# Moving squares to VectorE, two PSUM banks, and one output DMA for four in a fused RWKV and feed-forward kernel

## The chip, the cores and the metric

The kernel runs on all 8 cores of one Trainium2 chip, each core on one of 8 sequences, with no exchange between them. The metric is the device time in microseconds of the slowest core. Each core has TensorE (PE, with its weight loads shown as PEld), VectorE (DVE), ScalarE (ACT), GpSimd (POOL) and SyncE (SP); SP, ACT and POOL also issue DMAs. PSUM has 8 banks of 128 x 512 fp32; this kernel uses all of them: psA, psB, psO0 to psO3, and two for transposes.

## The reference

For each sequence of 4096 rows of width 1024 (cut to what matters):

```python
xn = ln(x);  xp = shift(xn)                       # one row later
k, v = mix(xn, xp) @ Wk, mix(xn, xp) @ Wv
r = sigmoid(mix(xn, xp) @ Wr)
u = x + (r * wkv(k, v)) @ Wo                      # wkv: a scan over the rows
yn = ln(u);  yp = shift(yn)
kk = square(relu((0.5 * yn + 0.5 * yp) @ Wfk))    # 1024 -> 4096
y = u + sigmoid(yn @ Wfr) * (kk @ Wfv)            # 4096 -> 1024
x1 = layernorm(x + y)
h = ln(x1)
z = silu(h @ dequant(fc1) + b1) @ dequant(fc2) + b2
out = layernorm(x1 + x1 + 0.5 * z)
```

## The kernel before

The 4096 rows of a core go in 8 halves of 512 rows (`NH = 8`, h = 0 to 7). `Sched` collects instructions in the order of the program text, one queue for each engine; an instruction waits for the last writer and the readers of the named buffers that it touches. The names are coarse: Q, T1 and T2 (each 128 x 4096 fp32, four row tiles j of 1024 columns) are one buffer each, so a write to one part of Q waits for a pending read of another.

The order of a half: `stage_mix_vr` (DVE, sixteen bf16 operands for v and r), `stage_attn` (k, v, scan, r, output projection, second normalization), `stage_fA`, `stage_tr1` of the next half, `stage_mid`, `stage_fB`, `stage_tail`. Then `stage_mix_vr` of the next half follows. Three pieces of the next half are put in earlier: `stage_pre` (load of x and first normalization) at m = 4 of fA by `mk_fillers`, `stage_tr1` behind fA, and `stage_mix_k` inside fB.

`ffn_pair` serves fA and fB. Its loop `cho` runs over two column halves of the output, the inner loop m over 32 tiles of the hidden width. For cho = 0 each m has eight matmuls into psA (m even) or psB (m odd) (L841), an evacuation into slot m of `bigbf`, and then `emit_mm2` of the tile before: four matmuls (L809), j = 0 to 3, accumulated over all m in psO0 to psO3. In fA the evacuation `kk_evac` is a Relu (L863) and an in-place Square (L867), both on ACT. For cho = 1 only `emit_mm2` runs, on the tiles kept in `bigbf`, and psA and psB are free. Behind each cho `comb1` or `comb2` reads the four banks on DVE (L875, L933).

In half 0 the fillers of fA also dequantize the two int32 weights: broadcasts on PE into psA and psB (L435), evictions on ACT (L441), products on DVE into `stb` (L452, L463, with a conversion at L459), and stores to DRAM on POOL's queue (L469, L476). `stage_pre` has four reductions on DVE, four squares with accumulation on ACT (L507), a Ln and an Exp on ACT (L517, L520), and four writes of ztm on DVE (L524).

`stage_tail` is the final normalization. `ln_fin` writes Q on DVE in four instructions, z0 to z3 (L524), and behind each `post_cb` issues a DMA of that tile to the output from POOL's queue (L947):

```python
ln_fin(f"{hh}_pl2", T2, "T2", Q, "Q", "B",
       post_cb=lambda j: E("q_gpsimd", lambda e, h=h, j=j: e.dma_start(
           out=out_h[HALF * h + 128 * j:HALF * h + 128 * (j + 1)],
           in_=Q[:, 1024 * j:1024 * (j + 1)]),
           reads=["Q"], writes=[f"od{h}"], tag=f"{hh}_out{j}"))
```

Of the kernel before, what the change touches and what calls it, by code (L numbers as in the profile page):

```python
# [10 lines left out]
AF = mybir.ActivationFunctionType  # L11
OP = mybir.AluOpType
# [4 lines left out]
HALF = 512  # L17
# [150 lines left out]
def build_program():  # L168
# [28 lines left out]
    out_h = nc.dram_tensor("out", [NH * HALF, D], F32, kind="ExternalOutput").ap()  # L197
# [25 lines left out]
    with contextlib.ExitStack() as st:  # L223
        T = lambda n, shp, d: st.enter_context(nc.sbuf_tensor(n, shp, d))
        x0 = T("x0", [128, 4096], F32)
        Q = T("Q", [128, 4096], F32)
        T1 = T("T1", [128, 4096], F32)
        T2 = T("T2", [128, 4096], F32)
# [4 lines left out]
        bigbf = T("bigbf", [128, 16384], BF16)  # L233
# [256 lines left out]
        def bbuf(slot):  # L490
            return f"bg{slot}"
# [22 lines left out]
        def ln_fin(tag, srcten, srcbuf, dstten, dstbuf, sg, post_cb=None):  # L514
            sm, svs, srs = stats[sg + "m"], stats[sg + "vs"], stats[sg + "rs"]
            bm, bvs, brs = f"st{sg}m", f"st{sg}vs", f"st{sg}rs"
            E("scalar", lambda e: e.activation(  # L517
                out=srs[:], in_=svs[:], func=AF.Ln, scale=1.0 / D, bias=ce5[:]),
              sreads=[bvs, "ce5"], writes=[brs], tag=f"{tag}_l")
            E("scalar", lambda e: e.activation(  # L520
                out=srs[:], in_=srs[:], func=AF.Exp, scale=-0.5),
              sreads=[brs], writes=[brs], tag=f"{tag}_e")
            for j in range(TT):
                E("vector", lambda e, j=j: e.tensor_scalar(  # L524
                    out=dstten[:, 1024 * j:1024 * (j + 1)],
                    in0=srcten[:, 1024 * j:1024 * (j + 1)],
                    scalar1=sm[:, j:j + 1], scalar2=srs[:, j:j + 1],
                    op0=OP.subtract, op1=OP.mult),
                  reads=[srcbuf], sreads=[bm, brs], writes=[dstbuf],
                  tag=f"{tag}_z{j}")  # L530
                if post_cb is not None:
                    post_cb(j)
# [89 lines left out]
        def stage_attn(h):  # L622
# [156 lines left out]
            for j in range(TT):  # L779
# [17 lines left out]
                for hi, pp, ppn in [(0, p0, p0n), (1, p1, p1n)]:  # L797
# [3 lines left out]
                        scale=2.0),  # L801
                      reads=[ppn], writes=["T1"], tag=f"{hh}_rr{j}{hi}")

        def emit_mm2(tagp, mp, cho, bias_close):
            mm, mpar = mp
            sl = (mm // 2) % 2
            last = (mm == FT - 1)
            for j in range(TT):
                E("tensor", lambda e, mm=mm, j=j, mpar=mpar, sl=sl: e.matmul(  # L809
                    psO[j][:],  # L810
                    bigbf[:, 512 * mm + 128 * j:512 * mm + 128 * (j + 1)],
                    fvb[:, 1024 * sl + 512 * mpar:1024 * sl + 512 * (mpar + 1)],
                    start=(mm == 0), stop=(last and not bias_close)),
                  reads=[bbuf(mm), f"fvb{2 * sl + mpar}"], writes=[f"psO{j}"],
                  tag=f"{tagp}m2_{cho}_{mm}_{j}")

        def ffn_pair(tagp, blkn, rown, scr_blk, scr_row, evac_fn, comb_fn,
# [41 lines left out]
        def stage_fA(h, fillers=None):  # L859
            hh = f"h{h}"  # L860

            def kk_evac(m, ps, psn, par):
                E("scalar", lambda e, ps=ps, m=m: e.activation(  # L863
                    out=bigbf[:, 512 * m:512 * (m + 1)], in_=ps[:],
                    func=AF.Relu),
                  reads=[psn], writes=[bbuf(m)], tag=f"{hh}_re{m}")
                E("scalar", lambda e, m=m: e.activation(  # L867
                    out=bigbf[:, 512 * m:512 * (m + 1)],
                    in_=bigbf[:, 512 * m:512 * (m + 1)], func=AF.Square),
                  reads=[bbuf(m)], writes=[bbuf(m)], tag=f"{hh}_sq{m}")  # L870

            def comb1(cho):
                for j in range(TT):
                    off = 1024 * j + 512 * cho
                    E("vector", lambda e, j=j, off=off: e.tensor_tensor(  # L875
                        out=sc_ekv[:], in0=T1[:, off:off + 512], in1=psO[j][:],
                        op=OP.mult),
                      reads=["T1", f"psO{j}"], writes=["ekv"],
                      tag=f"{hh}_g1{cho}{j}")
                    E("vector", lambda e, off=off: e.tensor_tensor(  # L880
                        out=T2[:, off:off + 512], in0=T2[:, off:off + 512],
                        in1=sc_ekv[:], op=OP.add),
                      reads=["ekv", "T2"], writes=["T2"], tag=f"{hh}_a1{cho}{j}")
                    if cho == 1:
                        ln_tile(f"{hh}_pl1", j, T2, "T2", "B", zt2, "zt2")

            ffn_pair(f"{hh}_fA", "s_fk", "s_fv", s_fk, s_fv, kk_evac, comb1,
                     False, fillers)
# [25 lines left out]
        def stage_fB(h):  # L914
            hh = f"h{h}"

            def silu_evac(m, ps, psn, par):
                E("scalar", lambda e, m=m, ps=ps: e.activation(  # L918
                    out=bigbf[:, 512 * m:512 * (m + 1)], in_=ps[:], func=AF.Silu,
                    bias=vfb1[:, m:m + 1]),  # L920
                  reads=[psn], sreads=["vfb1"], writes=[bbuf(m)],
                  tag=f"{hh}_si{m}")

            def comb2(cho):
                for j in range(TT):
                    E("tensor", lambda e, j=j, cho=cho: e.matmul(  # L926
                        psO[j][:], ones1[:],
                        b2row_b[0:1, 512 * cho:512 * (cho + 1)],
                        start=False, stop=True),
                      reads=["ones1", "b2row_b"], writes=[f"psO{j}"],  # L930
                      tag=f"{hh}_bz{cho}{j}")
                    off = 1024 * j + 512 * cho
                    E("vector", lambda e, j=j, off=off: e.scalar_tensor_tensor(  # L933
                        out=T2[:, off:off + 512], in0=Q[:, off:off + 512],
                        scalar=2.0, in1=psO[j][:], op0=OP.mult, op1=OP.add),
                      reads=["Q", f"psO{j}"], writes=["T2"],
                      tag=f"{hh}_c2{cho}{j}")

            ffn_pair(f"{hh}_fB", "s_w1", "s_w2", s_w1, s_w2, silu_evac, comb2,
                     True, fillers=mk_fB_fillers(h))  # L940

        def stage_tail(h):
            hh = f"h{h}"
            for j in range(TT):
                ln_tile(f"{hh}_pl2", j, T2, "T2", "B", zt2, "zt2")
            ln_fin(f"{hh}_pl2", T2, "T2", Q, "Q", "B",
                   post_cb=lambda j: E("q_gpsimd", lambda e, h=h, j=j: e.dma_start(  # L947
                       out=out_h[HALF * h + 128 * j:HALF * h + 128 * (j + 1)],
                       in_=Q[:, 1024 * j:1024 * (j + 1)]),
                       reads=["Q"], writes=[f"od{h}"], tag=f"{hh}_out{j}"))  # L950

        def mk_fillers(h):
            def fillers(m, cho):
# [81 lines left out]
```

How the kernel before makes its waits and increments, by code:

```python
        def run_stream(eng_name, eng):  # L150
            for it in items:
                if DMA_QUEUES.get(it["stream"], it["stream"]) != eng_name:
                    continue
                for s, v in sorted(it["waits"].items()):
                    eng.wait_ge(sems[s], v)
                inst = it["fn"](eng)
                if it["signals"]:
                    step = 16 if it["stream"] in DMA_QUEUES else 1
                    assert inst is not None, f"item {it['idx']} {it['tag']}"
                    inst.then_inc(sems[it["skey"]], step)
```

## Time and profile before

| | us |
|---|---|
| timed runs | 4634.52 and 4676.57, median 4655.55 |
| profiled execution, its own time | 4636.65 |
| its span on the slowest core (core 5) | 4635.0 |
| spans of the eight cores | 4589.3 to 4635.0 |
| PE, DVE, ACT busy on core 5 | 2987.7, 1373.3, 1243.6 |
| POOL busy on core 5 | 179.5 |

The mean granted TensorE clock is 0.801 to 0.804 of full speed on all cores. Rows of the trace are of core 5. Times in a timeline count from the start of the span. "[3.63 <-DMA out<-Q]" at the end of a row means that the engine was idle for 3.63 us before it and that this DMA's landing ended it. A "x4" merges four neighbours of one kind into one row, whose duration is then that of the group.

### The profile page before, as it was taken

Reading aid. Unit: us, or ns where it says so; the run is one execution under the profiler, and the core shown is the slowest. Engines: PE = TensorE matmul, PEld = TensorE weight load, DVE = VectorE, ACT = ScalarE, POOL = GpSimd, SP = SyncE. Lnnn points to the kernel's source line nnn. Section 1 sums busy time; section 2 is a strip of 40 time slices with the busy share of each in tenths; the row PEclk is TensorE's granted clock in tenths of the full one; section 3 lists DMA queues with packets and bytes.
Section 4 is the critical chain, followed back from the end, with each engine's and each line's share of the span. In section 5 each row is a group of like instructions: output and inputs, shape, how many; then the busy total and the mean of one; then the engine's idle time right before and its main releaser. Section 6 shows DMA issues by size and latency. Waiting matters only on the chain.

```text
span 4635.0 us, 40815 instructions; the slowest of 8 cores (4589.3 to 4635.0 us)
## 1 busy us (share of the span) xinstructions
PE 2987.7 (64%) x11840; PEld 1208.9 (26%) x11840; DVE 1373.3 (30%) x2587; ACT 1243.6 (27%) x1926; POOL 179.5 (4%) x316
## 2 busy tenths in 40 slices
PE   1121189969468855876486837694588558774876
PEld 0000022323123322332132313231233223321432
DVE  3221222431530155113611253115401551136111
ACT  1121133322232313321242214221323133212421
POOL 2112201200000000000000000000000000000000
PEclk9555666679779877988688968897798779886988
DMA  6565445534224321433132413342243214331333
GB/s 150 152 195 164 157 145 181 187 95 130 91 77 121 105 98 53 136 100 130 52 114 84 134 54 107 91 127 94 75 123 106 96 53 136 100 130 52 107 94 102
DMA packets 261225, 521.06 MB, mean 112 GB/s; under 512 B 26465, under 2 KB 82017, under 8 KB 250770
## 3 DMA queue, kind: packets, MB, share of 16 engines
q1 hardware_dynamic: 178096, 387.52, 26.7%
q0 software_dynamic: 24576, 79.28, 5.2%
q10 hardware_dynamic: 58338, 51.66, 3.9%
q8 instruction: 102, 1.67, 0.1%
q14 instruction: 113, 0.93, 0.1%
HBM read 457.54 MB, written 60.82 MB: 112 GB/s over the span
## 4 chain that ended last, share of the span: by engine, by line
PE 41%; DMA 23%; DVE 18%; ACT 8%; issue 7%; DVEq 1%; POOL 1%; ACTq 1%; SPq 0%; POOLq 0%
PE psO L809 14%; PE psA L841 9%; PE psB L841 8%; DMA fvb<-s_w 3%; DMA fvb<-s_fv 3%; DMA out<-Q 2%; DVE stB_sum L498 2%; DVE bigbf L581 2%; DMA s_fv<-stb 2%; DVE sc_bb L572 2%; PE psO L614 2%; DVE sc_aa L662 2%; DVE sc_bb L673 2%; DMA stf<-L_attn_Wfk 2%; DMA fkb<-s_w 1%
## 5 line engine op out<-in xcount | busy, mean ns | idle before, releaser
L809 PE MATMUL psO<-fvb,bigbf 128*128 128x512 bf16 x4096 | 1071.7, 397 | 205.8 <-DMA fvb<-s_w 68.7
L809 PEld LDWEIGHTS psO<-fvb,bigbf 128*128 128x128 bf16 x4096 | 392.3, 100 | 829.8 <-issue 447.8
L841 PE MATMUL psB<-TB,fkb 128*128 128x512 bf16 x2048 | 516.6, 398 | 38.2 <-DMA fkb<-s_fk 32.3
L614 PE MATMUL psO<-bigbf,wsm 128*128 128x512 bf16 x1024 | 293.2, 451 | 378.9 <-ACT rsg L706 253.3
L841 PE MATMUL psA<-TB,fkb 128*128 128x512 bf16 x2048 | 512.2, 395 | 13.1 <-DMA fkb<-s_fk 6.7
L614 PE MATMUL psA<-bigbf,wsm 128*128 128x512 bf16 x256 | 107.7, 543 | 392.2 <-DVE bigbf L588 174.1
L507 ACT ACTIVATE zt<-T,stB_nm 128x1024 bf16<-128x1024 f32 x64 | 73.5, 1148 | 847.2 <-DVE stB_m L504 847.2
L933 DVE SCALAR_TENSOR_TENSOR T<-Q,psO 128x512 f32<-128x512 f32 x64 | 44.0, 688 | 855.7 <-PE psO L926 850.7
L545 PE MATMUL psT<-ident_sb,ztm 128*128 128x128 bf16 x512 | 69.6, 292 | 344.9 <-DVE ztm L524 205.8
L841 PEld LDWEIGHTS psB<-TB,fkb 128*128 128x128 bf16 x2048 | 207.0, 102 | 317.0 <-issue 110.4
L875 DVE TENSOR_TENSOR sc_ekv<-T,psO 128x512 f32<-128x512 f32 x64 | 44.0, 688 | 803.2 <-PE psO L809 800.5
L841 PEld LDWEIGHTS psA<-TB,fkb 128*128 128x128 bf16 x2048 | 204.5, 101 | 285.3 <-issue 75.1
L614 PEld LDWEIGHTS psO<-bigbf,wsm 128*128 128x128 bf16 x1024 | 111.0, 111 | 562.3 <-issue 481.7
L682 ACT ACTIVATE sc_bb<-sc_bb,ce 128x512 f32<-128x512 f32 x64 | 46.2, 721 | 570.5 <-DVE vcb L679 570.5
L867 ACT ACTIVATE bigbf<-bigbf 128x512 bf16<-128x512 bf16 x256 | 161.1, 629 | 24.4 <-ACT bigbf L863 1.1
L344 ACT ACTIVATE stb<-stf 128x1024 bf16<-128x1024 f32 x60 | 62.7, 1054 | 372.3 <-DMA s_fv<-stb 66.4
L947 POOL DMA_DIRECT2D out<-Q x32 | 17.1, 533 | 3641.9 <-DVE Q L524 3635.6
L918 ACT ACTIVATE bigbf<-psA,vfb 128x512 bf16<-128x512 f32 x128 | 88.0, 687 | 240.5 <-PE psA L841 240.4
L918 ACT ACTIVATE bigbf<-psB,vfb 128x512 bf16<-128x512 f32 x128 | 87.9, 687 | 234.1 <-PE psB L841 234.0
L614 PEld LDWEIGHTS psA<-bigbf,wsm 128*128 128x128 bf16 x256 | 28.8, 117 | 464.4 <-issue 459.1
L733 PE MATMUL psO<-wsm,bigbf 128*128 128x512 bf16 x256 | 105.8, 413 | 66.5 <-DMA wsm<-s_wo 48.1
L545 PEld LDWEIGHTS psT<-ident_sb,ztm 128*128 128x128 bf16 x512 | 44.1, 125 | 372.4 <-issue 370.7
(136 smaller groups left out, 3122.9 us busy)
## 6 DMA issues: line engine op xcount, KB each, us to landing
fkb<-s_fk SPq DMA_DIRECT2D x256, 256.0 KB, 2.8
fvb<-s_fv SPq DMA_DIRECT2D x256, 256.0 KB, 2.8
fkb<-s_w SPq DMA_DIRECT2D x256, 256.0 KB, 2.8
fvb<-s_w SPq DMA_DIRECT2D x256, 256.0 KB, 2.9
stq<-L_ffn_fc_q ACTq DMA_DIRECT2D x128, 256.0 KB, 4.4
x<-xcore SPq DMA_DIRECT2D x8, 2048.0 KB, 9.2
wsm<-s_wk SPq DMA_DIRECT2D x16, 1024.0 KB, 7.0
wsm<-s_wv SPq DMA_DIRECT2D x16, 1024.0 KB, 7.5
```

Of the source, the lines that this page charges most:

```text
L498: E("vector", lambda e, j=j: e.reduce_sum(out=ssum[:, j:j + 1], in_=srcten[:, 1024 * j:1024 * (j + 1)], axis=AX.X), reads=[srcbuf], writes ...
L545: E("tensor", lambda e, ci=ci, j=j, pst=pst: e.transpose(pst[:, 128 * j:128 * (j + 1)], srcten[:, 1024 * j + 128 * ci:1024 * j + 128 * (ci ...
L572: E("vector", lambda e, ci=ci: e.tensor_tensor(out=sc_bb[:, 1:512], in0=TA[:, 512 * ci + 1:512 * (ci + 1)], in1=TA[:, 512 * ci:512 * (ci + ...
L581: E("vector", lambda e, ci=ci, vm=vm: e.scalar_tensor_tensor(out=bigbf[:, 512 * (slot + ci) + 1:512 * (slot + ci + 1)], in0=sc_bb[:, 1:512 ...
L614: E("tensor", lambda e, mo=mo, k=k, ps=ps, wt=wt: e.matmul(ps[:], wt[:, 1024 * (k % 4) + 128 * mo:1024 * (k % 4) + 128 * (mo + 1)], bigbf[ ...
L662: E("vector", lambda e, mo=mo, ese=ese: e.tensor_tensor_scan(out=sc_aa[:], data0=ew_t[:, ese], data1=sc_ekv[:], initial=vca[:, mo:mo + 1], ...
L673: E("vector", lambda e, mo=mo, ese=ese, bo=bo: e.tensor_tensor_scan(out=sc_bb[:, bo:bo + 512], data0=ew_t[:, ese], data1=T1[:, 512 * mo:51 ...
L733: E("tensor", lambda e, p0=p0, wt=wt, k=k, gsl=gsl: e.matmul(p0[:], bigbf[:, gsl], wt[:, 1024 * (k % 4):1024 * (k % 4) + 512], start=(k == ...
L809: E("tensor", lambda e, mm=mm, j=j, mpar=mpar, sl=sl: e.matmul(psO[j][:], bigbf[:, 512 * mm + 128 * j:512 * mm + 128 * (j + 1)], fvb[:, 10 ...
L841: E("tensor", lambda e, m=m, k=k, ps=ps, par=par: e.matmul(ps[:], fkb[:, 1024 * par + 128 * k:1024 * par + 128 * (k + 1)], TB[:, 512 * k:5 ...
L867: E("scalar", lambda e, m=m: e.activation(out=bigbf[:, 512 * m:512 * (m + 1)], in_=bigbf[:, 512 * m:512 * (m + 1)], func=AF.Square), reads ...
L918: E("scalar", lambda e, m=m, ps=ps: e.activation(out=bigbf[:, 512 * m:512 * (m + 1)], in_=ps[:], func=AF.Silu, bias=vfb1[:, m:m + 1]), rea ...
```

## The change

Three edits. The Square of fA goes from ACT to DVE as a product of the tile with itself. In the second column half (cho = 1) of both feed-forward blocks the accumulators of j = 0 and 1 are psA and psB in place of psO0 and psO1, in `emit_mm2`, `comb1` and `comb2`. The final normalization has no `post_cb`: one DMA of the whole half (2 MB) is issued behind the four writes.

```diff
+        def mm2bank(cho, j):
+            if cho == 1 and j == 0:
+                return psA, "psA"
+            if cho == 1 and j == 1:
+                return psB, "psB"
+            return psO[j], f"psO{j}"
...
             for j in range(TT):
-                E("tensor", lambda e, mm=mm, j=j, mpar=mpar, sl=sl: e.matmul(
-                    psO[j][:],
+                ps2, ps2n = mm2bank(cho, j)
+                E("tensor", lambda e, mm=mm, j=j, mpar=mpar, sl=sl,
+                  ps2=ps2: e.matmul(
+                    ps2[:],
...
-                E("scalar", lambda e, m=m: e.activation(
+                E("vector", lambda e, m=m: e.tensor_tensor(
                     out=bigbf[:, 512 * m:512 * (m + 1)],
-                    in_=bigbf[:, 512 * m:512 * (m + 1)], func=AF.Square),
+                    in0=bigbf[:, 512 * m:512 * (m + 1)],
+                    in1=bigbf[:, 512 * m:512 * (m + 1)], op=OP.mult),
                   reads=[bbuf(m)], writes=[bbuf(m)], tag=f"{hh}_sq{m}")
...
-            ln_fin(f"{hh}_pl2", T2, "T2", Q, "Q", "B",
-                   post_cb=lambda j: E("q_gpsimd", lambda e, h=h, j=j: e.dma_start(
-                       out=out_h[HALF * h + 128 * j:HALF * h + 128 * (j + 1)],
-                       in_=Q[:, 1024 * j:1024 * (j + 1)]),
-                       reads=["Q"], writes=[f"od{h}"], tag=f"{hh}_out{j}"))
+            ln_fin(f"{hh}_pl2", T2, "T2", Q, "Q", "B")
+            E("q_gpsimd", lambda e, h=h: e.dma_start(
+                out=out_h[HALF * h:HALF * (h + 1)].rearrange(
+                    "(j p) n -> p j n", p=128),
+                in_=Q[:].rearrange("p (j n) -> p j n", j=4)),
+              reads=["Q"], writes=[f"od{h}"], tag=f"{hh}_out")
```

## Rows read from the trace of the kernel before

**Rows 1.** Windows: stretch, its us, busy PE PEld DVE ACT POOL, granted clock, DMA

```profile
1665.00:1785.00 120.00, 49.60 (x153) 16.92 (x151) 74.29 (x141) 29.00 (x45) 2.13 (x4) 0.67 0.19 72
1852.00:1950.00 98.00, 87.20 (x386) 37.68 (x385) 8.98 (x16) 46.97 (x77) 0.00 (x0) 0.97 0.46 145
...
600.00:965.00 365.00, 327.02 (x638) 104.03 (x636) 124.44 (x208) 121.45 (x205) 51.48 (x93) 0.65 0.56 177
```

**Rows 2.** Waits: engine, its line, releaser; us in total, times, longest

```profile
DVE Q L524 <- DMA out<-Q: 124.6, 24, 11.3
```

**Rows 3.** Timeline from half 1's tail into half 2: start, us, engine, line, instruction

```profile
1679.21 0.81 DVE L524 TENSOR_SCALAR Q<-T,stB_m,stB_rs 128x1024 f32<-128x1024 f32 x1 [3.42 <-ACT stB_rs L520]
...
1684.76 3.62 PE L614 MATMUL psO<-bigbf,wsm 128*128 128x512 bf16 x16
...
1687.60 0.32 SPq L644 DMA_DIRECT2D wsm<-s_wv  x1
...
1697.18 0.81 DVE L524 TENSOR_SCALAR Q<-T,stB_m,stB_rs 128x1024 f32<-128x1024 f32 x1 [8.26 <-DMA out<-Q]
...
1700.21 0.58 PE L614 MATMUL psA<-bigbf,wsm 128*128 128x512 bf16 x1 [11.83 <-DVE bigbf L588]
...
1734.72 0.69 DVE L651 TENSOR_TENSOR sc_ekv<-T,psA 128x512 f32<-128x512 f32 x1
```

**Rows 4.** Timeline: the four writes of the same kind in `stage_mid`

```profile
1534.29 3.57 DVE L524 TENSOR_SCALAR Q<-T,stB_m,stB_rs 128x1024 f32<-128x1024 f32 x4 [7.68 <-ACT stB_rs L520]
```

**Rows 5.** Timeline: first and last z write of the last half

```profile
4614.26 0.81 DVE L524 TENSOR_SCALAR Q<-T,stB_m,stB_rs 128x1024 f32<-128x1024 f32 x1 [3.42 <-ACT stB_rs L520]
...
4627.60 0.81 DVE L524 TENSOR_SCALAR Q<-T,stB_m,stB_rs 128x1024 f32<-128x1024 f32 x1 [3.63 <-DMA out<-Q]
```

**Rows 6.** Source view of L947 (issue ns, landing), then landings of L558, L644

```profile
L947 POOL DMA_DIRECT2D out<-Q x32: 532/532/548, 1183.9 to 4629.0; - x32
...
DMA to landing us min/median/max: 2.9/2.9/8.6
...
DMA to landing us min/median/max: 7.8/9.2/24.6
...
DMA to landing us min/median/max: 4.7/5.2/10.1
```

**Rows 7.** Lines by form, L764: shapes, count, busy us, mean ns, idle before

```profile
L764 DVE TENSOR_TENSOR TB<-TA 128x511 bf16<-128x511 bf16 x64 | 27.2, 426 | 14.0 <-ACT TA L550 13.7 <-issue 0.3
```

**Rows 8.** Timeline: a steady tile of fA, half 2

```profile
1932.72 0.60 ACT L863 ACTIVATE bigbf<-psB 128x512 bf16<-128x512 f32 x1 [1.27 <-PE psB L841]
...
1933.41 0.63 ACT L867 ACTIVATE bigbf<-bigbf 128x512 bf16<-128x512 bf16 x1
...
1935.05 1.03 PE L809 MATMUL psO<-fvb,bigbf 128*128 128x512 bf16 x4
```

**Rows 9.** Timeline: behind `stage_pre` in fA, half 2

```profile
1880.01 3.58 DVE L524 TENSOR_SCALAR ztm<-x,stA_m,stA_rs 128x1024 bf16<-128x1024 f32 x4 [3.69 <-ACT stA_rs L520]
1880.41 0.63 ACT L867 ACTIVATE bigbf<-bigbf 128x512 bf16<-128x512 bf16 x1
...
1881.19 1.86 PE L809 MATMUL psO<-fvb,bigbf 128*128 128x512 bf16 x4 [4.51 <-ACT bigbf L867]
```

**Rows 10.** Timeline: a square in half 0's fA and what follows it

```profile
933.90 0.63 ACT L867 ACTIVATE bigbf<-bigbf 128x512 bf16<-128x512 bf16 x1
...
934.43 0.58 ACT L441 ACTIVATE scbc<-psA 128x512 f32<-128x512 f32 x1
...
939.45 0.69 DVE L463 TENSOR_TENSOR stb<-zt,scbc 128x512 bf16<-128x512 bf16 x1 [5.05 <-DMA s_w<-stb]
```

**Rows 11.** Fourth matmul of cho 1 (timeline); waits of L809 (source view)

```profile
1955.81 4.78 PE L809 MATMUL psO<-fvb,bigbf 128*128 128x512 bf16 x13 [1.00 <-DVE sc_ekv L875]
...
  DVE sc_ekv L875: 30.6, 32
...
  DVE T L933: 12.4, 32
```

More of the change, by code:

```diff
@@ L813, in emit_mm2 @@
                     start=(mm == 0), stop=(last and not bias_close)),
-                  reads=[bbuf(mm), f"fvb{2 * sl + mpar}"], writes=[f"psO{j}"],
+                  reads=[bbuf(mm), f"fvb{2 * sl + mpar}"], writes=[ps2n],
                   tag=f"{tagp}m2_{cho}_{mm}_{j}")
@@ L874, in comb1 @@
                     off = 1024 * j + 512 * cho
-                    E("vector", lambda e, j=j, off=off: e.tensor_tensor(
-                        out=sc_ekv[:], in0=T1[:, off:off + 512], in1=psO[j][:],
+                    ps2, ps2n = mm2bank(cho, j)
+                    E("vector", lambda e, j=j, off=off, ps2=ps2: e.tensor_tensor(
+                        out=sc_ekv[:], in0=T1[:, off:off + 512], in1=ps2[:],
                         op=OP.mult),
-                      reads=["T1", f"psO{j}"], writes=["ekv"],
+                      reads=["T1", ps2n], writes=["ekv"],
                       tag=f"{hh}_g1{cho}{j}")
@@ L925, in comb2 @@
                 for j in range(TT):
-                    E("tensor", lambda e, j=j, cho=cho: e.matmul(
-                        psO[j][:], ones1[:],
+                    ps2, ps2n = mm2bank(cho, j)
+                    E("tensor", lambda e, j=j, cho=cho, ps2=ps2: e.matmul(
+                        ps2[:], ones1[:],
                         b2row_b[0:1, 512 * cho:512 * (cho + 1)],
                         start=False, stop=True),
-                      reads=["ones1", "b2row_b"], writes=[f"psO{j}"],
+                      reads=["ones1", "b2row_b"], writes=[ps2n],
                       tag=f"{hh}_bz{cho}{j}")
                     off = 1024 * j + 512 * cho
-                    E("vector", lambda e, j=j, off=off: e.scalar_tensor_tensor(
+                    E("vector", lambda e, j=j, off=off, ps2=ps2: e.scalar_tensor_tensor(
                         out=T2[:, off:off + 512], in0=Q[:, off:off + 512],
-                        scalar=2.0, in1=psO[j][:], op0=OP.mult, op1=OP.add),
-                      reads=["Q", f"psO{j}"], writes=["T2"],
+                        scalar=2.0, in1=ps2[:], op0=OP.mult, op1=OP.add),
+                      reads=["Q", ps2n], writes=["T2"],
                       tag=f"{hh}_c2{cho}{j}")
```

## The prediction

> **What bounds the kernel now.** I read the per-core spans, the windows by stage, the waits, the timeline of one middle half, then single lines. A half of 512 rows takes 489 us, (4614.26 − 1679.21)/6 from the first z write of half 1 to that of half 7 [rows 3, 5], and falls into stretches with different limits. From the end of one half's second feed-forward block to the gate of the next (120 us of it) PE is busy 49.6 us at a granted clock of 0.67 and DVE 74.3 us [rows 1]: this is VectorE's stretch. The fA pass over m is PE's: 87.2 of 98 us at 0.97, near the full 2.4 GHz level, with DVE busy 9 us [rows 1]. The first half's fA, which also dequantizes, is PE's too: 327 of 365 us, at 0.65, between the two levels because PE starts and stops there [rows 1]. So a microsecond taken from DVE in the first stretch is a microsecond of the kernel, and one added to DVE in fA costs nothing unless PE waits for it.
>
> The waits name what stalls DVE in its own stretch: the final normalization's writes to Q wait for the output DMA, 124.6 us in 24 waits, three in each of eight halves [rows 2]. The cause is in the code: Q is one buffer to the scheduler, `post_cb` puts a DMA that reads Q behind each of the four z writes, and the next z has to wait until that DMA has landed.
>
> **The output DMA moved behind the four writes.** In the half shown, z0 starts at 1679.21 and z3 at 1697.18, after a wait of 8.26 us for a DMA. `mix_vr` of the next half stands behind z3 on DVE, PE's first v matmul waits for its slots (11.83 us idle), and the scan's first product (L651) comes when `mix_vr` is done, at 1734.72 [rows 3]. Without a DMA between them four such writes take 3.57 us [rows 4], so one starts 0.92 us after the other, (3.57 − 0.81)/3, that is 0.11 us after the end of the one before. Of the 124.6 us the last half holds 10.9 (three waits of 3.64, 3.63 and 3.63; the third is in [rows 5]). That leaves 113.7 us for the 21 waits of seven boundaries, less 21 × 0.11: **−111.4 us**.
>
> Is it passed on in full? After the change `mix_vr` starts at 1679.21 + 3.57 = 1682.8, 15.2 us earlier. PE's k matmuls end at 1684.76 + 3.62 = 1688.4, and the second half of the v weights is issued at 1687.60 [rows 3] and lands 4.7 to 10.1 us later [rows 6]. The first v tile needs that and the eighth slot of `mix_v`, which comes at about 1701 (each slot takes 2.2 us, 1700.21 − 1697.99); DVE ends `mix_r` and turns to L651 at 1734.7 − 15.2 = 1719.5. So 18 us of cover is left, and behind it the scan is DVE's and ACT's alone. The next write to Q that must wait for the DMA comes only with the output projection (L747), after the scan, so the single DMA of 2 MB is hidden at the seven boundaries.
>
> At the very end it is not. Z3 starts at 4627.60, 13.34 us after z0 [rows 5], and would start 2.76 after it: −10.6. Then 2 MB has to land instead of 0.5 MB: 2.9 us before [rows 6]; after, at least 2.9 and at most 4 × 2.9 = 11.6. The nearest row is the load of x, also 2 MB: 7.8 to 9.2 us in its fastest and its median issue [rows 6]. I take 8.9, +6.0: **−4.6 us** (bounds −10.6 to −1.9). The Trainium skill ("DMA: Bandwidth & Descriptors", section "Anatomy of one DMA — SWDGE (gpsimd) path") gives a fixed 2.0 us plus bytes over 436 GB/s. By that, an estimate, the big one takes 6.8 us, the end is −6.7 in place of −4.6, and the small one 3.2, near the 2.9 of the row.
>
> **The squares moved from ACT to DVE.** 256 instructions of 0.63 us leave ACT. On DVE the nearest row is the bf16 sum over 511 columns, 426 ns [rows 7]; with fp32 operands it would be 0.69. I take 0.43. In the steady fA tile the relu starts at 1932.72, the square ends at 1934.04, and the matmuls that read it start at 1935.05, behind another tile's eight [rows 8]: 1.0 us of cover, and DVE idles. Saved or lost: 0. At the last m there is no next tile to hide it; the square is 0.2 us shorter, 8 × 0.2 = **−1.6 us**.
>
> One place costs. At m = 4 `fillers` puts the next half's `stage_pre` in the queues, and DVE's part ends with four writes of ztm that wait for ACT's Exp. In ACT's queue relu 5 and square 5 come right behind that Exp, beside DVE's writes. On DVE square 5 comes behind the writes. In the row, the writes run from 1880.01 to 1883.59, ACT's square ends at 1881.04 and PE starts at 1881.19 [rows 9]. After: 1883.59 + 0.43 + 0.1 = 1884.1, so PE starts 2.9 us later, and square 6 follows at once. Nothing later absorbs it, since PE sets this stretch. This happens in the six halves 1 to 6: **+17.5 us**. The bounds: 0, if something else was late anyway, and 17.5 + 15 = 32.5, if the longer idle leaves 12 more matmuls at the 1.2 GHz level; four took 1.86 us after the wait in this place [rows 9] against 1.03 [rows 8], 0.21 each, six times.
>
> In the first half PE's matmul 5 comes behind broadcasts and is not waiting. There, squares stand before the dequantization on DVE. In its slowest part DVE waits 5.05 us for a DMA to free stb right after a square [rows 10], so 0.43 us is hidden; ACT's next eviction, which now starts right behind the square, gains a little. I take **−1 us**, bounds −6 to +36 (below).
>
> **The second column half's banks.** With psA and psB free, the first two matmuls of cho 1 need not wait for `comb`. But PE runs in order, j = 2 and 3 stay in psO2 and psO3, and the last of the four starts at 1955.81, released by the fourth product on DVE [rows 11]. That release doesn't move; the two that go early only wait later. **0 us**, bounds 0 to −43.0, all of the waits shown (30.6 + 12.4 in 64) [rows 11]. At the end of fB the next half's k matmuls now wait for the first reads of psA and psB; that delays nothing as long as they end before the eighth slot, 12 us after their end at 1688.4.
>
> **Sum**, against the profiled execution's 4636.65 us (span 4635.0 and 1.65 around it): −111.4 − 4.6 − 1.6 + 17.5 − 1 + 0 = −101.1, which gives **4535.5 us**, 2.2% less. The two timed runs are 4634.52 and 4676.57, median 4655.55; the sum stands with the faster.
>
> **Rivals.**
> *The first half's loop gets slower.* The conversions of the second weight (L459) now start up to 1.4 us later, behind a square that waits for its relu; 16 tiles × 1.4 plus 32 × 0.43 = 36 us, so 4572. Against it: the product after that conversion waits for a DMA [rows 10], and PE is busy 90% of that loop [rows 1]. 0.10.
> *VectorE holds up POOL's DMAs.* POOL writes descriptors for s_w while DVE now squares: 32 × 0.43 = 14 us, 4550. Against it: all 32 output issues took 532 to 548 ns [rows 6], the fourth of each half issued while DVE ran `mix_vr`. 0.05. The Trainium skill ("SBUF — State Buffer", section "SBUF: two separate sides") states such a lock between a VectorE op in a two-port mode and POOL's descriptors; these rows don't show it in the issue time.
> *The banks do pay.* Half of the 43 us: 4514; all: 4493. For it: the waits exist; against it: PE's order. 0.06.
> *The transfers collide.* The 2 MB go out with 2 MB of weights coming in. By the longest rows, 10.1 + 9.2 us, the v weights land at 1706.9, still before 1719.5. If the loss were half of the gain: 4590. 0.03.
> *Slower than before.* Squares late in every fA tile. The hand-over relu, DVE, PE would have to exceed its cover of about 1.2 us by 101/256 = 0.4 us to eat the gain, and by 0.76 us to be 2% slower (4730). No row of such a DVE instruction is above 0.69 us. 0.04.
>
> **Chances and range.** The forecast has 0.72, with a range of its own of 4515 to 4560. About 2% is what a measurement of this kernel can tell from no change; 2% below 4636.65 is 4544, inside that range, so of the 0.72 I give 0.52 to faster by over 2% and 0.20 to within. With the banks' 0.06: faster 0.58. Within 2%: 0.20 + 0.10 + 0.05 + 0.03 = 0.38. Slower: 0.04. The range for 8 in 10 takes in the half-paid banks at the low end and the upper bound of the first half's loop at the high end: 4510 to 4578.
>
> **What would show it.** Right: no wait of a Q write for the output DMA, four of them in 3.6 us; L651 some 16 us closer to the end of fB; one output DMA of 2 MB in each half; PE idle at m = 5 about 7.4 us in place of 4.5, released by DVE's square; the bank waits on j = 2 and 3, their last release unmoved; fA's first pass in half 0 within 5 us of its length. Wrong: PE waiting for squares in steady tiles, L651 waiting for PE after `mix_r`, or a half that is shortened by far more or less than 13 us.

## The result, and the profile after

The changed kernel takes 4536.7 us (median), and its ratio to the kernel before is 0.978, with a 95% interval of 0.974 to 0.982. Times, ratios and comparisons here use undisturbed executions alone (over all of them the median is 4544.0). In these the changed kernel took 4531 to 4549 us and the kernel before 4628 to 4637, but for one of 4676.6. The ratio takes that one in; without it the means, 4538.4 and 4632.2, give 0.980. The profiled execution took 4542.1 us (4636.65 before: −94.5), with a span of 4540.5 on its slowest core. The interval holds 0.98, so whether it is 2% faster or a little less is not decided by this measurement; that it is faster is.

The first lines of the page, the busy times of each engine:

```profile
span 4540.5 us, 40976 instructions; the slowest of 8 cores (4492.0 to 4540.5 us)
...
PE 2982.2 (66%) x11840; PEld 1206.1 (27%) x11840; DVE 1480.1 (33%) x2843; ACT 1083.6 (24%) x1670; POOL 168.3 (4%) x292
```

DVE's busy time is 107 us longer than before and ACT's 160 us shorter, while the span fell by 94.5. Busy totals don't tell where that came from; the stretches do. Line numbers have moved: the square is L876 (DVE), relu L872, the second matmuls L818, the output DMA L959; L524, L614, L644, L651 stay.

**The boundary.** Timeline of the changed kernel, half 1's tail into half 2, to be held against [rows 3] (start, us, engine, line, instruction, idle before):

```profile
1669.81 3.58 DVE L524 TENSOR_SCALAR Q<-T,stB_m,stB_rs 128x1024 f32<-128x1024 f32 x4 [3.41 <-ACT stB_rs L520]
...
1673.95 0.76 POOL L959 DMA_DIRECT2D out<-Q  x1 [477.03 <-DVE Q L524]
...
1678.51 0.32 SPq L644 DMA_DIRECT2D wsm<-s_wv  x1
...
1684.78 0.50 PE L614 MATMUL psA<-bigbf,wsm 128*128 128x512 bf16 x1 [2.09 <-DMA wsm<-s_wv]
...
1710.11 0.69 DVE L651 TENSOR_TENSOR sc_ekv<-T,psA 128x512 f32<-128x512 f32 x1
```

The four writes take 3.58 us in one piece, and the scan's first product follows z0 by 40.30 us (55.51 before). It is 40.3, or once 39.96, in all seven boundaries. DVE is nowhere idle for more than 0.46 us between the two, so its own work sets this time. A half now takes 476.4 us, (4528.23 − 1669.81)/6 from the first z write of half 1 to that of half 7, in place of 489.2: 12.8 less. PE does get a new small wait, 2.09 us for the v weights, since these now land beside the 2 MB of output (median landing of L644 7.8 us, 5.2 in [rows 6]); it lies in the cover (the time that PE has to spare here) and moves nothing.

**Behind `stage_pre`.** Timeline of fA in half 2, to be held against [rows 9]:

```profile
1856.51 3.58 DVE L524 TENSOR_SCALAR ztm<-x,stA_m,stA_rs 128x1024 bf16<-128x1024 f32 x4 [3.42 <-ACT stA_rs L520]
...
1860.00 0.76 DVE L876 TENSOR_TENSOR bigbf<-bigbf 128x512 bf16<-128x512 bf16 x2
...
1860.57 1.87 PE L818 MATMUL psO<-fvb,bigbf 128*128 128x512 bf16 x4 [6.22 <-DVE bigbf L876]
...
1862.22 3.62 PE L850 MATMUL psB<-TB,fkb 128*128 128x512 bf16 x8
```

The square stands behind the ztm writes, and PE waits 6.22 us for it (4.51 before). The eight matmuls behind the first four take 3.62 us; in the timeline of before, the eight in this place took 2.67:

```profile
1882.85 2.67 PE L841 MATMUL psB<-TB,fkb 128*128 128x512 bf16 x8
```

The windows over the twelve matmuls behind the wait, first before, then after (stretch, us, busy PE PEld DVE ACT POOL, granted clock, DMA), show why:

```profile
1881.00:1885.40 4.40, 4.21 (x13) 1.61 (x14) 2.37 (x3) 1.16 (x3) 0.00 (x0) 0.61 0.19 61
...
1860.50:1865.60 5.10, 5.03 (x12) 1.80 (x13) 0.26 (x1) 0.00 (x0) 0.00 (x0) 0.50 0.20 51
```

In the changed kernel all twelve run at the 1.2 GHz level (granted 0.50); before, the full level came back in the midst of the eight.

**Where the time went.** For a comparison that doesn't hang on which core was slowest, I took the start and end times of the same named instructions from the timelines of all eight cores of each profiled execution, summed the differences over the halves, and took the mean of the cores. Besides the two kernels it has a column for each experiment below whose stretches are read (us):

| stretch | before | changed | e1 | e2 | e3 | e11 | e6 | e7 | e9 |
|---|---|---|---|---|---|---|---|---|---|
| z0 to L651, seven boundaries | 391.5 | 281.8 | 281.7 | 396.4 | 394.5 | 281.3 | 281.7 | 281.3 | 281.3 |
| fA, first to last relu, halves 1 to 6 | 572.5 | 594.4 | 571.8 | 592.6 | 571.6 | 572.5 | 593.7 | 545.4 | 497.1 |
| the same, half 0 | 345.3 | 345.3 | 349.4 | 348.8 | 346.1 | 347.0 | 345.0 | 339.8 | 335.0 |
| fA, last relu to `stage_mid`'s first Q write, 8 halves | 632.1 | 631.0 | 634.0 | 634.0 | 632.1 | 633.2 | 592.7 | 631.5 | 594.7 |
| fB, last Silu to the tail's z0, 8 halves | 455.3 | 457.6 | 456.7 | 458.8 | 457.0 | 457.0 | 439.9 | 456.5 | 437.5 |
| last z0 to the end of the span | 20.7 | 12.3 | 12.3 | 20.7 | 20.7 | 12.7 | 12.3 | 12.3 | 12.3 |

The columns before and changed: −109.7 at the boundaries, +21.9 in fA's first pass, 0.0 in half 0, −1.1 and +2.3 behind the two first passes (where the banks are), −8.4 at the end, together −95.0. Rows on which the edits have no hold differ by 2 to 5 us between columns; less than that is not read from this table.

### The profile page after: what moved, and what is told of

Same layout as the page of the kernel before. It is cut to its first block, busy times and chain, and to the rows that moved or that the text cites. A ratio compares the mean times of both kernels' runs of the same rounds, so it can differ in the third digit from the quotient of the medians.

```text
span 4540.5 us, 40976 instructions; the slowest of 8 cores (4492.0 to 4540.5 us)
## 1 busy us (share of the span) xinstructions
PE 2982.2 (66%) x11840; PEld 1206.1 (27%) x11840; DVE 1480.1 (33%) x2843; ACT 1083.6 (24%) x1670; POOL 168.3 (4%) x292
## 4 chain that ended last, share of the span: by engine, by line
PE 41%; DMA 22%; DVE 19%; ACT 8%; issue 7%; DVEq 1%; ACTq 1%; POOL 1%; SPq 0%; POOLq 0%
PE psO L818 11%; PE psA L850 9%; PE psB L850 8%; DMA fvb<-s_w 3%; DMA fvb<-s_fv 3%; DVE bigbf L581 2%; DMA s_fv<-stb 2%; DVE stB_sum L498 2%; DMA s_w<-stb 2%; DVE sc_bb L572 2%; PE psO L614 2%; PE psA L818 2%; DMA fkb<-s_w 2%; DMA stf<-L_attn_Wfk 2%; DVE sc_aa L662 2%
## 5 line engine op out<-in xcount | busy, mean ns | idle before, releaser
L818 PE MATMUL psO<-fvb,bigbf 128*128 128x512 bf16 x3072 | 886.2, 399 | 96.2 <-DVE bigbf L876 43.5
L614 PE MATMUL psO<-bigbf,wsm 128*128 128x512 bf16 x1024 | 298.9, 457 | 384.7 <-ACT rsg L706 251.3
L818 PEld LDWEIGHTS psO<-fvb,bigbf 128*128 128x128 bf16 x3072 | 305.0, 101 | 543.9 <-issue 220.3
L876 DVE TENSOR_TENSOR bigbf<-bigbf 128x512 bf16<-128x512 bf16 x256 | 108.4, 425 | 682.9 <-ACT bigbf L872 682.9
L614 PE MATMUL psA<-bigbf,wsm 128*128 128x512 bf16 x256 | 97.6, 504 | 293.6 <-DVE sc_ekv L651 89.3
L818 PE MATMUL psA<-fvb,bigbf 128*128 128x512 bf16 x512 | 203.1, 397 | 132.1 <-DMA fvb<-s_w 73.8
L614 PEld LDWEIGHTS psO<-bigbf,wsm 128*128 128x128 bf16 x1024 | 112.9, 113 | 572.7 <-issue 498.0
L945 DVE SCALAR_TENSOR_TENSOR T<-Q,psO 128x512 f32<-128x512 f32 x48 | 33.0, 687 | 665.5 <-PE psO L938 661.4
L818 PE MATMUL psB<-fvb,bigbf 128*128 128x512 bf16 x512 | 203.0, 397 | 0.0
L872 ACT ACTIVATE bigbf<-psB 128x512 bf16<-128x512 f32 x128 | 76.3, 596 | 304.4 <-PE psB L850 273.5
```

Source lines behind the costliest of these rows:

```text
L614: E("tensor", lambda e, mo=mo, k=k, ps=ps, wt=wt: e.matmul(ps[:], wt[:, 1024 * (k % 4) + 128 * mo:1024 * (k % 4) + 128 * (mo + 1)], bigbf[ ...
L818: ps2=ps2: e.matmul(ps2[:], bigbf[:, 512 * mm + 128 * j:512 * mm + 128 * (j + 1)], fvb[:, 1024 * sl + 512 * mpar:1024 * sl + 512 * (mpar + ...
L872: E("scalar", lambda e, ps=ps, m=m: e.activation(out=bigbf[:, 512 * m:512 * (m + 1)], in_=ps[:], func=AF.Relu), reads=[psn], writes=[bbuf( ...
L876: E("vector", lambda e, m=m: e.tensor_tensor(out=bigbf[:, 512 * m:512 * (m + 1)], in0=bigbf[:, 512 * m:512 * (m + 1)], in1=bigbf[:, 512 * ...
```

## The experiments

**The parts one by one.** Four kernels: the kernel before with one part of the change, three times, and then with two. Each ratio is against the kernel before timed in the same round; it took 4640 to 4649 us in this round, and 4631 to 4640 and 4634 to 4650 in the two later ones, so times of different rounds are compared by their ratios.

e1_dma: the output DMA alone.

```diff
-            ln_fin(f"{hh}_pl2", T2, "T2", Q, "Q", "B",
-                   post_cb=lambda j: E("q_gpsimd", lambda e, h=h, j=j: e.dma_start(
...
+            ln_fin(f"{hh}_pl2", T2, "T2", Q, "Q", "B")
+            E("q_gpsimd", lambda e, h=h: e.dma_start(
...
+                in_=Q[:].rearrange("p (j n) -> p j n", j=4)),
+              reads=["Q"], writes=[f"od{h}"], tag=f"{hh}_out")
```

> Only the output DMA is changed (one 2 MB DMA behind the four z writes); squares stay on ScalarE and the banks as before. Theory (the parts add up as the two traces show them: -110 us at seven boundaries, -8.5 us at the end, +21 us from the squares, 0 from the banks): this part alone takes 118 us off, 4636.65 - 118 = 4518 us, ratio 0.974 to 0.975; z0 to the scan's first product 40.3 us in every half, and fA's first pass at the old 94 to 96 us. Rival (the squares on VectorE or the banks carry part of the gain): less than 95 us off, 4542 us or more, ratio 0.98 or above, with fA's first pass no shorter than in the changed kernel (98 to 101 us).

Measured: 4528.0 us, ratio 0.9752 (0.9738 to 0.9766). The boundaries have 281.7 us, the first pass stays at 571.8. The whole gain of the change is in this part; by the ratios (0.978, or 0.980 without the execution of 4676.6) it is larger without the others.

e2_sq: the squares alone.

```diff
-                E("scalar", lambda e, m=m: e.activation(
...
-                    in_=bigbf[:, 512 * m:512 * (m + 1)], func=AF.Square),
+                E("vector", lambda e, m=m: e.tensor_tensor(
...
+                    in1=bigbf[:, 512 * m:512 * (m + 1)], op=OP.mult),
```

> Only the squares go to VectorE; output DMAs and banks as before. Theory (square 5 stands behind the four ztm writes of stage_pre): fA's first pass grows by 3 to 5 us in halves 1 to 6 and by nothing in half 7, which has no stage_pre; PE's wait at m = 5 is 6 to 7.5 us and ends with VectorE's square; 4637 + 21 = 4658 us, ratio 1.004 to 1.006. Rival 1 (the longer first pass of the changed kernel came from the output transfer or another part): 4637 us, ratio 1.000, first pass 95 us. Rival 2 (VectorE's squares slow half 0's loop too): 4672 us or more, ratio 1.008, half 0's first pass 15 us or more longer.

Measured: 4668.3 us, ratio 1.0059 (1.0043 to 1.0076): a loss, of 20 to 35 us, with the first pass of halves 1 to 6 20 us longer and that of half 7 at 83.2 us (82.0 before). Waits of PE for the squares in e2 (engine, line, releaser; us in total, times, longest):

```profile
PE psO L814 <- DVE bigbf L872: 44.5, 13, 7.2
```

and in e1, where ACT squares:

```profile
PE psO L814 <- ACT bigbf L872: 30.1, 13, 4.6
```

Thirteen waits in both, six of them behind `stage_pre`; those six are what grew. The rest of the loss lies in rows of the table on which this edit has no hold.

e3_bank: the banks alone.

```diff
+        def mm2bank(cho, j):
+            if cho == 1 and j == 0:
+                return psA, "psA"
+            if cho == 1 and j == 1:
+                return psB, "psB"
+            return psO[j], f"psO{j}"
...
-                    psO[j][:],
+                    ps2[:],
```

> Only the banks of the second column half are changed (psA and psB for j = 0 and 1, psO2 and psO3 kept for j = 2 and 3). Theory (PE runs in order and the last release, the fourth read by VectorE, does not move): 0 us, ratio 0.998 to 1.002; PE's waits for the two readers (VectorE's product and VectorE's scalar_tensor_tensor) still sum to 40 to 50 us, now on j = 2 and 3. Rival (half of the 43 us of waits is saved): 4615 us, ratio 0.995, waits near 20 us.

Measured: 4646.2 us, ratio 1.0002 (0.9989 to 1.0015). PE's waits for the two readers:

```profile
PE psO L818 <- DVE sc_ekv L885: 36.8, 8, 4.6
...
PE psO L818 <- DVE T L944: 14.4, 16, 1.4
```

Before they were 30.6 in 32 waits and 12.4 in 32 [rows 11]. There are a quarter to half as many now, longer ones, and their sum has not fallen: the waits were moved together, not removed.

e4_dma_bank: the changed kernel with the squares on ACT.

```diff
-                E("vector", lambda e, m=m: e.tensor_tensor(
...
+                E("scalar", lambda e, m=m: e.activation(
...
+                    in_=bigbf[:, 512 * m:512 * (m + 1)], func=AF.Square),
```

> The changed kernel with the squares back on ScalarE (output DMA and banks as in the change). Theory: 21 us less than the changed kernel and the same as the output DMA alone: 4518 us, ratio 0.974 to 0.975, so faster than both kernels; PE's wait at m = 5 back at 3 to 4.6 us. Rival (the squares' cost is the trace's noise): 4540 us, ratio 0.978 to 0.979, as the changed kernel.

Measured: 4527.2 us, ratio 0.9754 (0.9718 to 0.9789), where e1 is: 0.3% under the changed kernel's 0.978 (0.5% under 0.980), with intervals that overlap. PE's wait at m = 5, the mean of 48 (six halves, eight cores), is 3.99 us, as against 4.03 before and 6.70 in the changed kernel.

**Moved or merged?** e5_four: the changed kernel with four DMAs of 0.5 MB behind the fourth write.

```diff
+            for j in range(TT):
+                E("q_gpsimd", lambda e, h=h, j=j: e.dma_start(
+                    out=out_h[HALF * h + 128 * j:HALF * h + 128 * (j + 1)],
+                    in_=Q[:, 1024 * j:1024 * (j + 1)]),
+                  reads=["Q"], writes=[f"od{h}"], tag=f"{hh}_out{j}")
```

> The changed kernel with four output DMAs of 0.5 MB, all issued behind the fourth z write, in place of one of 2 MB: moved, but not merged. Theory (the gain is the move; merging is worth nothing at the boundaries): z0 to the scan's first product stays at 40.3 us in every half, and the end of the program, from the last half's z0 to the end of the span, stays at 12 to 15 us (12.3 with the one DMA). Rival (merging itself is worth something, through POOL's issue or the transfer): z0 to the first product 42 us or more, or an end of 16 us or more. One time near 4540 us either way.

Measured: 4543.9 us, one execution and no ratio. At the boundaries the theory holds: 40.30 us, once 39.95. At the end the rival does: from z0 to the end 20.5 us, where one DMA has 12.3 and the kernel before 20.7. POOL's timeline in e5 at the end:

```profile
4525.89 0.53 POOL L960 DMA_DIRECT2D out<-Q  x1 [438.86 <-DVE Q L524]
4529.35 0.53 POOL L960 DMA_DIRECT2D out<-Q  x1 [2.93 <-DMA out<-Q]
4532.80 0.53 POOL L960 DMA_DIRECT2D out<-Q  x1 [2.92 <-DMA out<-Q]
4536.25 0.53 POOL L960 DMA_DIRECT2D out<-Q  x1 [2.92 <-DMA out<-Q]
```

The four don't overlap: all write the buffer `od{h}`, which is one to the scheduler as Q is, so each is issued only when the one before has landed. At a boundary nobody waits for that; at the end it costs what the z writes had cost before. The end's gain is the merging's, the boundaries' gain the move's. Four DMAs with four names, which could overlap, were not run.

**What the squares wait for.** e11_z_late: the changed kernel; of `stage_pre`, the four ztm writes alone are moved. Three helpers take `stage_pre` apart here and below: `pre_tile(h, j)` is `ln_tile` on quarter j of x, `pre_rs(h)` the Ln and Exp of `ln_fin`, `pre_z(h, j)` its write j.

```diff
+                if h + 1 < NH and 8 <= m <= 14 and m % 2 == 0:
+                    out.append(lambda m=m: pre_z(h + 1, (m - 8) // 2))
```

> The changed kernel with one thing moved: of stage_pre for halves 1 to 7 everything stays at m = 4 but the four ztm writes, which come singly at m = 8, 10, 12, 14. Theory (the squares' price is the four writes ahead of square 5, nothing else in stage_pre): PE's wait at m = 5 goes back to 4 to 5 us, as it was with ScalarE's square, fA's first pass in halves 1 to 6 falls by 18 to 24 us in all (from 594 to 570 to 576 as the mean of the eight cores), and 20 us are gained: 4512 to 4524 us, ratio 0.973 to 0.975. Rival (the statistics ahead of the writes hold the squares back): the wait at m = 5 stays above 6 us, 4535 us or more, ratio 0.977 or above.

Measured: ratio 0.9774 (0.9739 to 0.9808), median 4527.4 us. This interval holds the ratios of the theory and of its rival; the trace tells them apart. The first pass is back at 572.5 us, the very figure of before, and the wait at m = 5 at 3.74 us. Timeline of e11 there:

```profile
1856.42 0.91 DVE L892 TENSOR_TENSOR bigbf<-bigbf 128x512 bf16<-128x512 bf16 x2 [3.83 <-ACT bigbf L888]
...
1856.99 1.44 PE L834 MATMUL psO<-fvb,bigbf 128*128 128x512 bf16 x4 [3.96 <-DVE bigbf L892]
```

Squares 5 and 6 run as soon as their relus have ended, and PE starts 0.1 us behind the first. It was the four writes.

e7_spread: the rest of the normalization taken out of m = 4 too, and put between the squares of later tiles.

```diff
+                if h + 1 < NH and 12 <= m <= 18 and m % 2 == 0:
+                    out.append(lambda m=m: pre_tile(h + 1, (m - 12) // 2))
+                if h + 1 < NH and m == 20:
+                    out.append(lambda: pre_rs(h + 1))
+                if h + 1 < NH and 22 <= m <= 28 and m % 2 == 0:
+                    out.append(lambda m=m: pre_z(h + 1, (m - 22) // 2))
```

> The changed kernel with stage_pre taken apart for halves 1 to 7: the load of x stays at m = 4, the four tiles of the normalization come at m = 12, 14, 16, 18, the Ln and Exp at m = 20, the four ztm writes at m = 22, 24, 26, 28, one between two squares each time. Theory (the squares cost what they cost because square 5 is queued behind four writes that wait for Exp): PE's wait at m = 5 of 6 to 7 us disappears, fA's first pass falls from 98 to 101 us to 88 to 93 us in halves 1 to 6, and the time falls by 35 to 55 us to 4485 to 4505 us, ratio 0.967 to 0.971. Rival (VectorE or ScalarE are simply fuller with the squares and the normalization in the same pass, wherever it stands): first pass 96 us or more, 4530 to 4540 us, ratio 0.977 to 0.979.

Measured: ratio 0.9656 (0.9636 to 0.9677); the first pass has 90.9 us a half (545.4/6). The wait that the kernel before had in this place goes as well. What PE still waits for a square in all of e7:

```profile
PE psO L830 <- DVE bigbf L888: 3.8, 8, 0.5
```

Eight waits of half a microsecond, the last m of each half. In the steady tile a square on DVE costs PE nothing.

**What the banks wait for.** e6_rot: the changed kernel with the banks of cho 1 rotated, so that the early reads free what is needed.

```diff
-            if cho == 1 and j == 0:
-                return psA, "psA"
-            if cho == 1 and j == 1:
-                return psB, "psB"
+            if cho == 1:
+                return [(psA, "psA"), (psB, "psB"),
+                        (psO[0], "psO0"), (psO[1], "psO1")][j]
```

> The changed kernel with the four banks of the second column half rotated: j = 0 to 3 go to psA, psB, psO0, psO1, so that none of the first four matmuls needs VectorE's late reads. Theory (the change's bank edit gave nothing because j = 2 and 3 still wait for the third and fourth read): PE's waits for those two readers fall from 48 us to under 12 us, and 25 to 40 us are gained: 4499 to 4514 us, ratio 0.970 to 0.973. Rival (the second column half is paced by the loads of fvb, so the waits turn up there): bank waits fall as well, but PE's waits for fvb rise by about as much, 4530 to 4540 us, ratio 0.977 to 0.979.

Measured: 4475.2 us, ratio 0.9652 (0.9632 to 0.9672), more than the theory asked. First the changed kernel at the start of cho 1 in half 2 (timeline of PE):

```profile
1934.03 0.38 PE L818 MATMUL psA<-fvb,bigbf 128*128 128x512 bf16 x1
1934.25 0.38 PE L818 MATMUL psB<-fvb,bigbf 128*128 128x512 bf16 x1
1937.66 0.58 PE L818 MATMUL psO<-fvb,bigbf 128*128 128x512 bf16 x1 [3.04 <-DVE sc_ekv L886]
1939.25 0.58 PE L818 MATMUL psO<-fvb,bigbf 128*128 128x512 bf16 x1 [1.00 <-DVE sc_ekv L886]
1939.63 0.63 PE L818 MATMUL psA<-fvb,bigbf 128*128 128x512 bf16 x1
1940.06 0.63 PE L818 MATMUL psB<-fvb,bigbf 128*128 128x512 bf16 x1
```

and its window there (stretch, us, busy PE PEld DVE ACT POOL, granted clock, DMA):

```profile
1931.00:1951.00 20.00, 14.29 (x52) 5.23 (x50) 5.94 (x9) 0.60 (x1) 0.00 (x0) 0.83 0.23 67
```

Then e6 in the same place, timeline and window:

```profile
1902.09 0.38 PE L817 MATMUL psA<-fvb,bigbf 128*128 128x512 bf16 x1
1902.31 0.38 PE L817 MATMUL psB<-fvb,bigbf 128*128 128x512 bf16 x1
1904.14 0.38 PE L817 MATMUL psO<-fvb,bigbf 128*128 128x512 bf16 x1 [1.45 <-DVE sc_ekv L885]
1904.35 0.38 PE L817 MATMUL psA<-fvb,bigbf 128*128 128x512 bf16 x1
```

```profile
1899.00:1919.00 20.00, 15.00 (x67) 5.95 (x66) 5.94 (x9) 0.60 (x1) 0.00 (x0) 1.00 0.37 105
```

The waits fall from 3.04 + 1.00 to 1.45. After them e6 starts a matmul each 0.21 us at a granted clock of 1.00; the changed kernel starts one each 0.43 us for the next 4 us (1939.63 to 1943.89), and the clock over the window is 0.83. Waits over the whole kernel, first the changed one, then e6:

```profile
PE psO L818 <- DVE sc_ekv L886: 34.1, 16, 4.2
PE psO L818 <- DVE T L945: 14.4, 16, 1.4
...
PE psO L817 <- DVE sc_ekv L885: 12.5, 8, 2.3
PE psO L817 <- DVE T L944: 2.8, 7, 0.4
```

PE's bank waits fall from 48.5 us (34.1 + 14.4) to 15.3 (12.5 + 2.8), 33 us, but the two stretches get 38.3 and 17.7 us shorter, 56 together: the rest are matmuls that no longer run at the lower level (counted in the last section). The rival is out: in these stretches PE waits 126.8 us for fvb in the changed kernel and 128.9 in e6, means of the eight cores.

**Together.** e8_rot_spread has e6's banks and e7's order.

```diff
+            if cho == 1:
+                return [(psA, "psA"), (psB, "psB"),
+                        (psO[0], "psO0"), (psO[1], "psO1")][j]
...
+                    out.append(lambda m=m: pre_tile(h + 1, (m - 12) // 2))
...
+                    out.append(lambda: pre_rs(h + 1))
...
+                    out.append(lambda m=m: pre_z(h + 1, (m - 22) // 2))
```

> Both at once: rotated banks and the normalization spread over m = 12 to 28, squares on VectorE, one output DMA. Theory (the two gains lie in different stretches and add): 4539 - 32 - 45 = 4460 us, between 4444 and 4480, ratio 0.958 to 0.966, faster than both kernels. Rival (one of the two gains is given back to the loads): as the better of the two alone, 4485 us or more, ratio 0.967 or above.

Measured: 4421.1 us, ratio 0.9536 (0.9517 to 0.9555). Four executions took 4419 to 4423 us, and the ratio is theirs; the profiled one took 4467.6 and has no column in the table. The two gains add, both larger than I had priced them.

e10_act_sq is e8 with the squares on ACT.

```diff
-                E("vector", lambda e, m=m: e.tensor_tensor(
...
+                E("scalar", lambda e, m=m: e.activation(
...
+                    in_=bigbf[:, 512 * m:512 * (m + 1)], func=AF.Square),
```

> The kernel with rotated banks and the spread normalization, but the squares back on ScalarE. Theory (with nothing long ahead of them, the squares cost PE the same on either engine): 4415 to 4427 us, ratio 0.952 to 0.955, fA's first pass of halves 1 to 6 at 545 to 555 us. Rival 1 (relu, square and the normalization's own squares together make ScalarE late): 4435 us or more, ratio 0.956 or above. Rival 2 (VectorE's squares cost something in every tile): 4405 us or less, ratio 0.950 or below.

Measured: ratio 0.9551 (0.9533 to 0.9569); the executions behind it took 4428 to 4434 us, between the ranges of the theory and of rival 1. The difference from e8 lies inside the intervals: whether VectorE is the better place by a tenth of a per cent is left open. Rival 2 is out.

e9_x_early is e8 with the load of x moved out of fA, to the attention part behind the output projection's loop.

```diff
-                if m == 4 and h + 1 < NH:
-                    out.append(lambda: stage_pre(h + 1))
...
+            if h + 1 < NH:
+                load_x(h + 1)
             ln_fin(f"{hh}_ln2", Q, "Q", ztm, "ztm", "B")
```

> The kernel with rotated banks and the spread normalization, and the 2 MB load of x issued in the attention part, behind the output projection, in place of m = 4 in fA. Theory (at m = 4 the load of x stands ahead of the fkb loads on SP's queue and PE waits 4 to 6 us for fkb in each of six or seven halves): those waits fall from about 30 us to under 10, the first pass of halves 1 to 6 falls from 550 to 515 to 530 us, 25 to 35 us gained: 4386 to 4396 us, ratio 0.946 to 0.948. Rival (the load then delays the weights of the next stage by as much): 4415 us or more, ratio 0.953 or above.

Measured: 4382.3 us, ratio 0.9448 (0.9431 to 0.9464), the fastest here, faster than both kernels. PE's waits for fkb in fA of e9:

```profile
PE psA L867 <- DMA fkb<-s_fk: 8.2, 12, 1.3
...
PE psB L867 <- DMA fkb<-s_fk: 2.7, 4, 1.0
```

and in e7, where x is loaded at m = 4:

```profile
PE psB L862 <- DMA fkb<-s_fk: 30.1, 12, 5.0
...
PE psA L862 <- DMA fkb<-s_fk: 14.1, 21, 2.9
```

33 us of waits are gone and the first pass is 48 us shorter than in e7, again by more than the waits; 7 us of it come back in half 0, whose attention part now takes 335 us from the first scan to the first relu (328 in e10).

## Why the prediction was right, and where it wasn't

The step that failed is the price of the squares behind `stage_pre`. The forecast put +17.5 us into the sum, for PE's longer wait alone; the lower clock behind that wait stood in the upper bound and got nothing in the sum. The runs showed +21.9 us in that pass, and e2, with the squares alone, is 20 to 35 us slower, where the forecast's terms for the squares come to +14.9 (17.5 − 1.6 − 1). In e2's first pass 20.1 us of its loss are found (592.6 − 572.5); where the rest comes from stays open.

The forecast was 4535.5 us, made as −101.1 against the profiled 4636.65; the profiled execution lost 94.5, the means 93.8 (4632.2 − 4538.4), and the time is inside the range. That the median of 4536.7 lies so near to 4535.5 is luck: the profiled execution from which the forecast counts was the slowest of the five at 4628 to 4637. The ratio forecast, 4535.5/4636.65 = 0.978, is the one measured, but by luck: the measured one takes in the execution of 4676.6, and is 0.980 without it. The main chance, faster by over 2%, is neither confirmed nor refuted by an interval of 0.974 to 0.982. Step by step, with the figures of the table:

- *The output DMA at seven boundaries:* −111.4 forecast, −109.7 measured, −109.8 in e1 alone. Passed on in full, as argued: L651 comes 15 us closer to z0 (16 were forecast to fB's end). The collision with the v weights exists (landing 7.8 in place of 5.2 us, waits of 2.0 to 2.1 us on PE at five of the seven) and is covered.
- *The end:* −4.6 forecast, −8.4 measured, inside the bounds. The z writes gave their 10.6 us. The mis-sized term is the landing of 2 MB, for which I took the 8.9 us of the load of x: the source view of L959 has 7.0 at the fastest.

```profile
L959 POOL DMA_DIRECT2D out<-Q x8: 743/744/757, 1196.2 to 4532.4; - x8
...
DMA to landing us min/median/max: 7.0/7.7/14.3
```

  With 7.0 the loss is 4.1 us in place of 6.0, which leaves −6.5. The other 2 us are a DRAIN of POOL that starts when the last output DMA has landed; the forecast had no term for it. Source view of L223, before and after:

```profile
L223 POOLq DRAIN  x1: 2842/2842/2842, 4632.0 to 4632.0; - x1
...
L223 POOLq DRAIN  x1: 882/882/882, 4539.4 to 4539.4; - x1
```

  It takes 2.84 us in every run here with four output DMAs a half (e5 among them) and 0.88 in every run with one; why is not shown. The Trainium skill ("DMA: Bandwidth & Descriptors", section "Anatomy of one DMA — SWDGE (gpsimd) path"), with a fixed 2.0 us and 436 GB/s, gave an estimate of 6.8 us for this transfer, and the trace's 7.0 agrees with it; the row I preferred was the worse guide. I had also put the end's gain down to the move. e5 shows that it is the merging's.
- *The squares behind `stage_pre`:* +17.5 forecast, +21.9 measured. The place, the cause and the wait were right: PE's wait grows by 2.67 us (4.03 to 6.70, means of 48) for the 2.9 forecast, and e11 undoes it by moving the four writes. What I had left to the upper bound was the clock: 1.0 us more in each half passes between the wait and the last relu (69.4 us in place of 68.4), (2.67 + 1.0) × 6 = 22.0. Most of it is the twelve matmuls behind the wait, 4.79 us in place of 3.94 (means of the same 48). The bound had the right cause, with twelve more matmuls at the lower level in each half and 15 us for them. But the wait of before had left some eight of those twelve there already; about four more came, 5 to 6 us.
- *The last m:* −1.6 forecast from 0.2 us each. In halves 1 to 7 PE's wait for the last square is 0.70 us before and 0.50 or 0.51 after, 1.4 in all; half 0 has none. The table can't show a sum that small.
- *The first half's loop:* −1 forecast, 0.0 measured. Its rival at 4572 is out: 345.3 us in both kernels. e1 and e2 read 349, with and without the squares, so that is scatter.
- *VectorE and POOL's descriptors:* the rival at 4550 is out. The 64 dequantized writes of s_w took 540 ns to issue at the median in both kernels and landed in 3.3 us in both. The Trainium skill ("SBUF — State Buffer", section "SBUF: two separate sides") states a lock between a VectorE op in a two-port mode and POOL's descriptors; no run here shows it.
- *The banks:* 0 forecast, ratio 1.0002 in e3. The argument, that PE runs in order and the last release doesn't move, is shown from both sides: e3 leaves the sum of the waits as it was, e6 changes the order of the banks and gains 56 us. My bound for what free banks could give, 43 us, was the sum of the waits, and too small: it left out the clock behind them.

So the sum came within 7 us because its large term was right, and by luck: two errors of about 4 us, at the end and behind `stage_pre`, had opposite signs. Of the rest, 1.7 us are the boundaries and 1 the first half's loop; what is left is no larger than the scatter between columns of the table.

## What to carry to other kernels

Where a scheduler tracks a whole tile as one buffer, a read of a part blocks the next write of another part: put reads behind the last write, and merge what writes one buffer. An instruction moved to an idle engine costs what stands ahead of it in that engine's queue, not its own duration; look for the one place in the loop where that queue holds something that waits. And free buffers help only if the last one needed is among them: use the fresh ones first and reuse those that are released first, in order.

## What the runs showed that I had not expected

The price of a short wait on PE is more than the wait. Three times waits were removed, and three times the stretch shortened by more: 56 us for 33 us of bank waits (e6), 49 us for 40 us behind `stage_pre` (e7: 594.4 − 545.4, for 6 × 6.70), 48 us for 33 us of fkb waits (e9 against e7). Behind the waits at the banks and at m = 5 the rows above have matmuls 0.41 to 0.43 us apart, where 0.21 to 0.22 is the distance at the full level; the windows show it as well, 0.83 granted with the waits at the banks and 1.00 without.

A count over all halves and cores bears this out. In the stretches named, every matmul that starts more than 0.3 us behind the one before, with no wait between, counts with what it has over 0.216 us (us, means of the eight cores):

| | waits of PE for | these waits | late matmuls | the stretch |
|---|---|---|---|---|
| changed to e6, behind both first passes | the banks' readers | 48.8 to 13.4 | 38.8 to 17.9 | −56.0 |
| changed to e7, first pass, halves 1 to 6 | the squares | 40.2 to 0.3 | 28.5 to 17.0 | −49.0 |
| e7 to e9, first pass, halves 1 to 6 | fkb | 44.2 to 9.1 | 17.0 to 4.7 | −48.3 |
| before to changed, first pass, halves 1 to 6 | the squares | 24.3 to 40.2 | 23.6 to 28.5 | +21.9 |

The two together give each stretch's change to within 2.5 us. In a stretch that PE bounds, waits of 1 to 7 us that I had priced at their length were worth about 1.2 to 1.7 times that.
